# Turning feed-forward inputs in VectorE blocks and DMAs instead of on TensorE

### Which function is being tuned?

```python
x = x + 0.5 * ffn(layernorm(x))
x = x + attention(layernorm(x))     # 16 heads of 64, window 32
x = x + 0.5 * ffn(layernorm(x))

def ffn(x):                          # x_prev: the token before, zero at a sequence's start
    xr = mu_r * x + (1.0 - mu_r) * x_prev
    xk = mu_k * x + (1.0 - mu_k) * x_prev
    return sigmoid(xr @ W_r.T) * (square(relu(xk @ W_k.T)) @ W_v.T)

# in attention, ahead of the output projection
gates = xn @ W_gates + b_gates
out = out * sigmoid(gates)[..., None]
```

### Which lines change?

VectorE transposes `y` in 32x32 blocks into `y_blocks`, and SyncE issues 32 DMAs for each group and layer that carry the blocks to their places in `yT`: 2 sequences x 4 x 4 blocks, each DMA with 32 partitions and 2 runs of 32 floats. This holds for the groups from the fourth on in layer 0 and all but the last two in layer 1. The gates have `wg` (32 columns, 16 of them zero) as stationary operand in four column tiles, with 128 tokens moving in each; bias and exponential are one ScalarE instruction, and VectorE turns the result back.

```diff
+            def place(layer, gg):
+                sp.wait_ge(s_yblocks[layer], by_blocks(layer, gg))
+                there = yT[layer][:, :, 1:].rearrange("c b (t j q) -> c b t j q", t=2, j=4)
+                here = y_blocks[layer][:, :].rearrange("p (b t k q) -> p b t k q", b=2, t=2, k=4)
+                for b in range(2):
+                    for j in range(4):
+                        for k in range(4):
+                            sp.dma_start(there[32 * k:32 * k + 32, b, :, j, :], here[32 * j:32 * j + 32, b, :, k, :]
+                                         ).then_inc(s_yplaced[layer], 16)
...
+                if s >= 0 and group(s + 3):
+                    place(0, g + 3)
+                if s < GROUPS - 1 and group(s - 1):
+                    place(1, g - 1)
...
-                for i in range(TILES):
-                    tokens = zT[gg % 2][:, WINDOW + 128 * i:WINDOW + 128 * i + 128]
-                    op = mm(ps[:, bank, 16 * i:16 * i + 16], tokens, wg[:, :], start=True, stop=True)
+                blocks = zT[gg % 2][:, WINDOW:].rearrange("c (n j q) -> c n j q", j=4, q=32)
+                for j in range(4):
+                    op = mm(ps[32 * j:32 * j + 32, bank, 0:128], wg[:, :], blocks[:, :, j, :], start=True, stop=True)
...
-                    if q == 2 and not late and group(s + 3):
-                        turn(WORK_BANK[2, "T1"], y[0], s_yTp[0], g + 4, s_y[0], s_yT[0])
-                    if q == 3 and not late and group(s - 1):
-                        turn(WORK_BANK[3, "T2"], y[1], s_yTp[1], g, s_y[1], s_yT[1])
...
-                    if q == 2 and group(s + 3):
-                        turned(WORK_BANK[2, "T1"], 0, g + 3)
-                    if q == 3 and group(s - 1):
-                        turned(WORK_BANK[3, "T2"], 1, g - 1)
...
+            def turn_blocks(layer, gg):
+                dve.wait_ge(s_y[layer], gg + 1)
+                dve.transpose(y_blocks[layer][:, :], y[layer][:, :, :].rearrange("p n c -> p (n c)")
+                              ).then_inc(s_yblocks[layer], 1)
...
+            def gate_turn(gg):
+                dve.wait_ge(s_gexp, gg + 1)
+                dve.transpose(gate[gg % 2][:, :, :].rearrange("p n h -> p (n h)"),
+                              gate_rows[:, :, :].rearrange("p n q -> p (n q)")).then_inc(s_g, 1)
...
                     if group(s):
                         by_factor(WORK_BANK[q, "F"], quad)
+                    if q == 2 and group(s + 3):
+                        turn_blocks(0, g + 3)
+                    if q == 3 and group(s - 1):
+                        turn_blocks(1, g - 1)
                     if q == 0 and group(s - 2):
                         mix(1, g - 2)
                     if q == 3 and group(s + 3):
...
             def difference(layer, gg):
-                pool.wait_ge(s_yT[layer], gg + 1)
+                pool.wait_ge(*turned_input(layer, gg))
```

More of the change, by code:

```diff
@@ L74, in macaron @@
         mu = sb("mu", [128, 2])
-        gate_bias = sb("gate_bias", [128, HEADS])
-        wg = sb("wg", [128, HEADS])
+        gate_bias = sb("gate_bias", [128, 1])
+        wg = sb("wg", [128, 32])
         fold_qk = [sb(n, [128, HEADS, 128], f32r) for n in ("fold_qk_hi", "fold_qk_lo")]
@@ L91, in macaron @@
         z_parts = sb("z_parts", [128, TILES, 2, DIM], f16)
-        gate = [sb(f"gate{i}", [128, TILES, HEADS]) for i in range(2)]
+        gate = [sb(f"gate{i}", [128, TILES, 32]) for i in range(2)]
+        gate_rows = sb("gate_rows", [128, TILES, 32])
         U = sb("U", [128, HEADS, 4, WINDOW])
@@ L115, in macaron @@
         y = [sb(f"y{i}", [128, TILES, DIM]) for i in range(2)]
+        y_blocks = [sb(f"y_blocks{i}", [128, GROUP]) for i in range(2)]
         yT = [sb(f"yT{i}", [128, 2, SEQ + 1]) for i in range(2)]
@@ L161, in macaron @@
         s_khi, s_klo = ([sem(f"{n}{i + 1}") for i in range(2)] for n in ("s_khi", "s_klo"))
+        s_yblocks, s_yplaced = ([sem(f"{n}{i + 1}") for i in range(2)] for n in ("s_yblocks", "s_yplaced"))
         s_link, s_store = sem("s_link"), sem("s_store")
@@ L170, in split_count, with by_blocks, turned_input @@
             return gg + 1 - (3 if layer == 0 else 0)
+        def by_blocks(layer, gg):
+            return max(gg - 2, 0) if layer == 0 else min(gg + 1, GROUPS - 2)
+        def turned_input(layer, gg):
+            if layer == 0 and gg < 3:
+                return s_yT[0], gg + 1
+            if layer == 1 and gg == GROUPS - 2:
+                return s_yT[1], 1
+            return s_yplaced[layer], 16 * 32 * by_blocks(layer, gg)
         def group(s):
@@ L300, in gates @@
                 take(bank)
-                for i in range(TILES):
-                    tokens = zT[gg % 2][:, WINDOW + 128 * i:WINDOW + 128 * i + 128]
-                    op = mm(ps[:, bank, 16 * i:16 * i + 16], tokens, wg[:, :], start=True, stop=True)
+                blocks = zT[gg % 2][:, WINDOW:].rearrange("c (n j q) -> c n j q", j=4, q=32)
+                for j in range(4):
+                    op = mm(ps[32 * j:32 * j + 32, bank, 0:128], wg[:, :], blocks[:, :, j, :], start=True, stop=True)
                 op.then_inc(s_gp, 1)
-                holder[bank] = (s_g, gg + 1)
+                holder[bank] = (s_gexp, gg + 1)
             def query_head(bank, h, count):
@@ L426, in epilogue @@
                 factor(7, last)
-                turn(0, y[1], s_yTp[1], gg + 1, s_y[1], s_yT[1])
+                pe.wait_ge(s_y[1], gg + 1)
+                turn(0, y[1], s_yTp[1], 1, s_y[1], s_yT[1])
                 output(6, last - 1)
@@ L572, in _ @@
             act.dma_start(mu[:, 1:2], mu_k.rearrange("(p a) -> p a", a=1)).then_inc(s_mu, 16)
-            act.dma_start(wg[:, :], w_gates).then_inc(s_wgates, 16)
-            act.dma_start(gate_bias[:, :], b_gates.rearrange("(a h) -> a h", a=1).to_broadcast([128, HEADS])
-                          ).then_inc(s_wgates, 16)
+            act.dma_start(wg[:, 0:HEADS], w_gates).then_inc(s_wgates, 16)
+            for i in range(8):
+                act.dma_start(gate_bias[HEADS * i:HEADS * i + HEADS, :], b_gates.rearrange("(h a) -> h a", a=1)
+                              ).then_inc(s_wgates, 16)
             def turned(bank, layer, gg):
-                act.wait_ge(s_yTp[layer], gg + 1)
+                act.wait_ge(s_yTp[layer], gg + 1 if layer == 0 else 1)
                 act.activation(yT[layer][:, :, 1:], ps[:, bank, :].rearrange("p (b n) -> p b n", b=2),
@@ L598, in turned_z, with gate_exp @@
                 act.activation(zT[gg % 2][:, WINDOW:], ps[:, bank, :], ACT.Copy).then_inc(s_zT, 1)
-            def gate_exp(gg):
-                act.wait_ge(s_g, gg + 1)
-                act.activation(gate[gg % 2][:, :, :], gate[gg % 2][:, :, :], ACT.Exp, scale=-1.0).then_inc(s_gexp, 1)
+            def gate_exp(bank, gg):
+                act.wait_ge(s_gp, gg + 1)
+                if gg == 0:
+                    act.wait_ge(s_wg, 1)
+                else:
+                    act.wait_ge(s_g, gg)
+                act.activation(gate_rows[:, :, :], ps[:, bank, 0:128].rearrange("p (n q) -> p n q", q=32), ACT.Exp,
+                               scale=-1.0, bias=gate_bias[:, 0:1]).then_inc(s_gexp, 1)
             def query_out(bank, gg, h):
@@ L719, in prologue @@
                         folded_vo_out(1, (0, 1))
-                        gate_exp(0)
+                        gate_exp(7, 0)
                         act.activation(wk_hi[:, :], ffn_wT[:, 1, :], ACT.Copy).then_inc(s_wkhi, 1)
@@ L725, in prologue @@
                         turned(7, 0, 2)
-                gate_exp(1)
+                gate_exp(6, 1)
             def slot(g, s, quads):
@@ L778, in slot @@
                     if q == 2 and group(s + 2):
+                        gate_exp(WORK_BANK[2, "G"], g + 2)
                         act.wait_ge(s_zk, 48 * (g + 2))
                         act.activation(z_parts[:, :, 0, :], z[:, :, :], ACT.Copy).then_inc(s_zhi, 1)
-                        gate_exp(g + 2)
                     if q == 3 and group(s + 3):
@@ L809, in _ @@
                 dve.memset(yT[i][:, :, 0:1], 0.0)
+            dve.memset(wg[:, HEADS:], 0.0)
             dve.memset(mean_var[:, :, :], 1.0).then_inc(s_pad, 1)
@@ L934, in epilogue @@
                 normalised_half(0)
-                dve.wait_ge(s_yT[1], gg + 1)
+                dve.wait_ge(*turned_input(1, gg))
                 dve.tensor_tensor(xk[1][:, :].rearrange("p (b n) -> p b n", b=2), yT[1][:, :, 1:],
@@ L1022, in prologue @@
                 dve.wait_ge(s_gam, 16)
-                dve.wait_ge(s_wgates, 32)
-                dve.tensor_scalar(wg[:, :], wg[:, :], gam[:, 0:1], None, ALU.mult).then_inc(s_wg, 1)
+                dve.wait_ge(s_wgates, 16 * 9)
+                dve.tensor_scalar(gate_bias[:, :], gate_bias[:, :], -1.0, None, ALU.mult)
+                dve.tensor_scalar(wg[:, 0:HEADS], wg[:, 0:HEADS], gam[:, 0:1], None, ALU.mult).then_inc(s_wg, 1)
                 z_low(0)
@@ L1027, in prologue @@
                 add(1)
```

(13 more changed lines are left out.)

### What does the profiler show before the change?

The page is one execution under the profiler, slowest core; times in us unless marked ns, Lnnn a source line. Parts: engine busy times, 40 slices in busy tenths (PEclk is TensorE's granted clock), DMA queues, the critical chain, the costliest instruction groups (busy, mean ns, idle before and its releaser), DMA issues.

```text
span 856.5 us, 17507 instructions
## 1 busy us (share of the span) xinstructions
PE 819.9 (96%) x6586; PEld 597.5 (70%) x6586; DVE 727.1 (85%) x2174; ACT 634.3 (74%) x1261; POOL 131.8 (15%) x118
## 2 busy tenths in 40 slices
PE   5789999999999999999999999999999999999876
PEld 4656777677767767777777777777777777766555
DVE  5679888888889888888988888898888888878894
ACT  4557868697786869778786977878697787766652
POOL 0000110211212131111213121121212112010100
PEclk9799999999999999999999999999999999999998
DMA  8200000000000000000000000000000000000000
GB/s 266 79 25 1 8 18 1 26 13 26 13 24 2 13 26 13 25 14 26 1 13 26 13 25 14 25 2 13 26 13 25 14 25 2 13 24 14 1 13 26
DMA packets 19188, 20.31 MB, mean 24 GB/s; under 512 B 1952, under 2 KB 13216, under 8 KB 19104
## 3 DMA queue, kind: packets, MB, share of 16 engines
q1 hardware_dynamic: 18384, 19.17, 7.1%
q10 hardware_dynamic: 720, 0.02, 0.0%
HBM read 6.86 MB, written 4.19 MB: 13 GB/s over the span
## 4 chain that ended last, share of the span: by engine, by line
PE 86%; DVE 9%; ACT 3%; issue 1%; DMA 0%; DVEq 0%; ACTq 0%
PE ps L364 24%; PE ps L531 13%; PE ps L381 7%; PE ps L286 6%; PE ps L309 6%; PE ps L311 6%; PE ps L310 6%; PE ps L555 3%; PE ps L386 3%; PE ps L357 3%; PE ps L261 2%; PE ps L303 2%; PE ps L276 1%; ACT t L606 1%; DVE m_half L1091 1%
## 5 line engine op out<-in xcount | busy, mean ns | idle before, releaser
L364 PEld LDWEIGHTS ps<-fold_vo,U 128*128 128x128 f32 x2048 | 238.2, 192 | 4.0 <-ACT U L647 1.6
L364 PE MATMUL ps<-fold_vo,U 128*128 128x128 f32 x2048 | 240.6, 276 | 0.2 <-ACT U L647 0.2
L642 ACT ACTIVATE P_hi<-P 128x512 f16<-128x512 f32 x128 | 78.5, 631 | 127.3 <-DVE P L882 125.9
L606 ACT ACTIVATE t<-ps 128x512 f32<-128x512 f32 x256 | 139.6, 606 | 9.3 <-PE ps L311 4.8
L647 ACT ACTIVATE U<-ps 128x512 f32<-128x512 f32 x256 | 132.3, 616 | 15.5 <-PE ps L386 15.5
L1091 DVE TRANSPOSE_TENSOR_REDUCE m_half<-ps 128x16 f32<-128x512 f32 x128 | 89.3, 709 | 46.6 <-PE ps L531 39.0
L531 PE MATMUL ps<-t,zT 128*32 128x512 f32 x1024 | 123.1, 598 | 0.6 <-ACT ps L734 0.6
L309 PE MATMUL ps<-zT_hi,fold_qk_lo 128*128 128x512 f32 x256 | 101.5, 397 | 1.3 <-ACT fold_vo L627 1.3
L311 PE MATMUL ps<-zT_hi,fold_qk_hi 128*128 128x512 f32 x256 | 100.7, 393 | 0.0
L310 PE MATMUL ps<-zT_lo,fold_qk_hi 128*128 128x512 f32 x256 | 100.4, 392 | 0.0
L886 DVE TENSOR_TENSOR P_lo<-P,P_hi 128x1024 f16<-128x1024 f32 x64 | 78.0, 1218 | 23.7 <-ACT P_hi L642 23.7
(11 more groups left out here) (130 smaller groups left out, 1274.4 us busy)
## 6 DMA issues: line engine op xcount, KB each, us to landing
z_own<-z_parts SPq DMA_DIRECT2D x16, 256.0 KB, 2.3
out_dram<-x SPq DMA_DIRECT2D x15, 256.0 KB, 2.3
z_prev<-z_parts SPq DMA_DIRECT2D x16, 192.0 KB, 2.6
t<-in_L_attn_W_qkv_dram SPq DMA_DIRECT2D x3, 512.0 KB, 6.3
z_prev<-z_parts SPq DMA_DIRECT2D x16, 48.0 KB, 2.1
x<-in_L_attn_x_dram SPq DMA_DIRECT2D x2, 256.0 KB, 3.6
t<-in_L_attn_W_out_dram SPq DMA_DIRECT2D x1, 512.0 KB, 8.5
cst<-in_constants_dram SPq DMA_DIRECT2D x1, 280.0 KB, 6.5
```

The source lines that it names most:

```text
L364: op = mm(ps[:, bank, 0:128], U[:, h, :, :].rearrange("p b q -> p (b q)"), fold_vo[:, h, :], start=(h == 0), stop=(h == HEADS - 1))
L606: act.activation(t[gg % 2][:, h, :], ps[:, bank, :], ACT.Copy).then_inc(s_tev, 1)
L642: act.activation(P_hi[:, i, :], P[quad % 2][:, i, :], ACT.Copy).then_inc(s_phi, 1)
```

### How fast was the old version?

| what | value |
|---|---|
| median of 3 runs | 859.39 us (855.17 to 860.1) |
| profiled execution | 858.37 us, its span 856.5 us |
| busy: PE, DVE, ACT, POOL | 96%, 85%, 74%, 15% of the span |
| chain that ended last | PE 86%, DVE 9%, ACT 3% |
| granted TensorE clock | 0.988 of full speed, mean |
| the difference on GpSimd in the slot shown below | 1.04 us |
| `z_prev<-z_parts`, 48 KB, from issue to landing | 2.1 us, median |
| start of `z_own<-z_parts` in two slots in a row | 452.69 and 502.52 us, 49.8 us apart |

### What did the forecast say?

TensorE, busy for 96% of the span, was taken as the bound. Waits for late inputs, 13 x 5.6 + 14 x 4.3 = 133 us with TensorE's savings hidden inside them, gave 990 us, range 915 to 1080 us.

### Did it help?

Slower: a run takes 37.8% more time than it did.

The changed kernel takes 1183.36 us (median of 4 runs, 1181.19 to 1185.29), beside 859.52 us for the kernel before in the same comparison: a ratio of 1.378, 95% interval 1.376 to 1.381. It is slower by some 324 us.

The account below looks back on a forecast made before the run.

Parts of the forecast that it names:

- The main cause: On SyncE's queue, 64 small DMAs in a steady 49.8 us slot deliver turned inputs late, so TensorE stands still.
- the size of one issue: On SyncE's queue, each small DMA was taken at 0.5 us to issue, 16 us for 32.
- how the two delays add: At the two mixes of a slot, 5.6 us and 4.3 us lost: 13 x 5.6 + 14 x 4.3 = 133 us.
- The saving on TensorE: 27 input turns removed and 16 gate products shrunk save about 26 us at best, all inside the waits.
- The direction: The whole kernel was expected to be slower by over 1%, with chance 0.82.
- the order of events: On SyncE's queue, the first set lands late at 503.2 us; the second queues behind it, landing near 519 us.
- the landing time: After a set's 32 issues on SyncE, the data take 2.1 us more to land.
- VectorE's turn: Each of the 27 block turns that VectorE gains takes about 0.7 us.
- the turns' time on VectorE: VectorE's 27 block turns of about 0.7 us are mostly taken up by its idle time.
- The way to the other side: SyncE issues several times faster, both sets land in time, TensorE's saving counts fully: 836 us; faster by over 1%, chance 0.13.

### Why was the prediction wrong?

**The main cause, and it was foreseen.** The kernel is slower because GpSimd, VectorE and TensorE wait, in every full slot, for 64 small DMAs that one queue issues one after another, 0.64 us each: 41.73 us in a row between the first block turn and the last landing. Two runs show it. With all 864 DMAs and all block turns added to the kernel before, but their data unread, it took 860.39 us, 0.3% more than the 856.66 us of the kernel before beside it: the copies are harmless until somebody waits for them. With the same bytes in half as many DMAs (one sequence lands a column early there, so the values differ, the amount of work does not) the changed kernel took 898.68 us instead of 1183.36 us: what is waited for is the number of issues.

**What failed: the size of one issue.** The prediction took 0.5 us for each issue, and named 0.54 to 0.64 us from start to start in the same breath. The 0.49 us that it went by were, in the kernel before, those of a copy that the queue issued after a pause of 20 us; the copies right behind it took 0.60 us. The changed kernel has 0.60 us too, 0.64 us from start to start. From the first issue of a slot to the last landing that makes 42.9 us (590.80 to 633.72 us), where the prediction had 64 x 0.5 + 2.1 = 34.1 us: for this term the prediction is short by 8.8 us in each slot.

**What failed second: how the two delays add.** The prediction let the first set cost 5.6 us in a slot and the second 4.3 us, 9.9 us in all, since TensorE wants the results somewhat later than VectorE mixes; how the 4.3 us come about is not worked out there. A slot grew by 73.55 - 49.8 = 23.7 us. The second mix follows the queue alone, as VectorE's idle time of 7.02 us right ahead of it shows. It starts 634.93 - 590.07 = 44.9 us after the block turn starts; before, the multiplications ahead of that point ended at 484.45 us and the second mix began at 458.72 + 49.8 = 508.5 us, 24.1 us later. So it comes 20.8 us later than before, and the slot grew by all of that. With the prediction's own 34.1 us in place of 42.9 us it would still have been 20.8 - 8.8 = 12.0 us, not 9.9: some 2 us of slack that the prediction granted were not there. TensorE does not wait for the mix alone. ScalarE waited for it in all 27 cases, 291.0 us in total, and at the second mix of the slot TensorE stood still for 4.29 us for GpSimd's `kact`, which came behind the late difference on GpSimd. That the slack was lost in these waits is read from the rows and was not tried by itself.

**What was left out: the clock behind a gap.** The remaining 3 us of a slot lie between the second mix and the next block turn, 28.7 us where 25.7 us stood before. There TensorE starts with the granted clock near half of full speed (0.54 from 635.9 to 646.8 us), and the stretch from the attention products to those with `factor_rows` took 6.96 us where it took 4.15 us before. Those are 2.8 of the 3 us; no run tried the clock by itself. TensorE's busy time over the run grew from 819.9 to 878.6 us although it had fewer instructions.

**The saving on TensorE.** The prediction put the turns and gates at 26 us at best, and said that they vanish inside the waits. The gates by themselves, with every input turned by TensorE, took 854.45 us beside 856.66 us, which is 2.2 us won and not 10; no gain from either is to be seen in the changed kernel, where TensorE stood still for 11.09 us at the first mix of the slot shown.

**What held.** The direction; the order of events (the first set late, the second queued behind it); the landing time, 1.8 us from the start of an issue where 2.1 us were assumed; VectorE's turn, 0.70 us; and that the turns' time on VectorE is mostly taken up by its idle time, as the run with unread copies shows.

**The way to the other side.** The prediction's fast case, 836 us, needed issues several times faster than any row. (26 us less than before would be 833 us.) Each issue record of the block copies has at least 0.585 us, so that case never came near. The Trainium skill advises, in the rules for kernel authors of its page DMA: Bandwidth & Descriptors, to coalesce many small transfers into a large one; the trace agrees as far as it was tried here, 1183.36 us with 32 DMAs for a set and 898.68 us with 16. Of issuing from more than one engine, the same page says (in the section Issuing engines are not separate DMA queues) that the time a sequencer takes to initiate a DMA "is usually small relative to the DMA itself". Here one issue of 0.60 us is a third of the 1.8 us in which its DMA lands, and for a set it is the other way round: 32 issues take 20.6 us. No run here issues the copies from a second engine.

### What carries over to other kernels?

A copy split into N small DMAs on one queue takes N issues before its last byte can land, however few bytes there are: multiply the start-to-start time of issues in the kernel's own steady slots, not the shortest record in sight, by N, and set it against the time between producer and consumer. If two such sets share a queue, add the first to the second. And price the work behind a long wait at the clock that the wait leaves.

### What did the runs show of the hardware that was not expected?

- The issue of an 8 KB copy between two tiles in SBUF took 0.60 us, 0.64 us from start to start, and a 16 KB copy with twice the pieces 0.64 us from start to start as well. The store of 256 KB to DRAM from the same queue took 0.38 us after a pause of the queue, but 0.60 us where it followed other copies at once (at 482.94 us in the run with unread copies). Why was not tried.
- SyncE's queue taken up for 43.73 us of each slot (some 1.3 us of it waiting), with 64 DMAs of 128-byte pieces, slowed a kernel in which TensorE is busy for 96% by only 0.3% (ratio 1.0031, interval 1.0016 to 1.0046).
- After TensorE's idle stretch of 11.09 us the granted clock was 0.50, the lower of its two levels, 1.2 GHz; the same product took 2.07 us there and 1.06 us at full speed.
